# Reciprocal ahead of the maximum, and one more group of B rows spread by TensorE in the first step

**Profiler page.** One profiled execution on the slowest core, in us unless ns is written; L12 is line 12 of the kernel. 1 busy time (PEld: TensorE's weight loads), 2 busy tenths in 40 slices (PEclk: granted clock), 3 DMA queues, 4 the chain that ended last, 5 costly groups with the idle time before them and its releaser, 6 DMA issues. The chain is left out here.

```text
span 414.8 us, 5308 instructions; the slowest of 8 cores (412.4 to 414.8 us)
## 1 busy us (share of the span) xinstructions
PE 373.7 (90%) x1646; PEld 247.3 (60%) x1646; DVE 344.6 (83%) x374; ACT 275.8 (66%) x636; POOL 291.1 (70%) x190
## 2 busy tenths in 40 slices
PE   8927999999999999999999978899899999988896
PEld 4514565566565665656656656687466555646675
DVE  2489989999999999999999999994666787567824
ACT  3598499498498498498588678642856455435543
POOL 2058999999999999999999798774344455413300
PEclk9966999999999999999999989899999999999999
DMA  5489299199398099189077679100800000000000
GB/s 105 143 209 265 51 253 270 33 217 272 82 244 254 6 213 267 31 216 261 34 187 237 197 216 284 53 1 5 275 2 0 2 1 2 0 2 0 1 2 25
DMA packets 22903, 50.96 MB, mean 123 GB/s; under 512 B 3126, under 2 KB 11930, under 8 KB 22876
## 3 DMA queue, kind: packets, MB, share of 16 engines
q1 hardware_dynamic: 22876, 50.63, 45.2%
HBM read 48.99 MB, written 1.64 MB: 122 GB/s over the span
## 5 line engine op out<-in xcount | busy, mean ns | idle before, releaser
L323 POOL TENSOR_TENSOR hs<-hs,Cb 128x960 f32<-128x960 f32 (+1 forms) x96 | 180.7, 1911 | 13.3 <-DVE hs L627 11.7
L827 PE MATMUL psY<-hs,eye 128*128 128x320 f32 (+1 forms) x512 | 143.6, 429 | 0.0
L627 DVE TENSOR_TENSOR_SCAN hs<-dA,psB 128x960 f32<-128x960 f32 (+1 forms) x72 | 130.5, 1838 | 0.7 <-ACT dA L451 0.6
L827 PEld LDWEIGHTS psY<-hs,eye 128*128 128x128 f32 x512 | 98.8, 195 | 36.9 <-issue 4.1
L451 ACT ACTIVATE dA<-dt,A 128x319 f32<-128x319 f32 x184 | 86.5, 547 | 0.0
L607 DVE TENSOR_TENSOR psB<-Bb,psV 128x960 f32<-128x960 f32 (+1 forms) x70 | 67.7, 997 | 1.1
L1041 POOL TENSOR_TENSOR pr<-pr,rinv 128x512 f32<-128x512 f32 x32 | 33.3, 1042 | 41.9 <-DVE rinv L1487 41.8
L311 POOL TENSOR_TENSOR dB<-Bb,dtu 128x960 f32<-128x960 f32 x24 | 53.4, 2223 | 4.0 <-DMA Bb<-bc_rows 4.0
L627 DVE TENSOR_TENSOR_SCAN hs<-psB,dB 128x960 f32<-128x960 f32 x24 | 51.6, 2151 | 0.8 <-ACT psB L451 0.5
L1358 ACT ACTIVATE pr<-at_S,nmax 128x256 f32<-128x256 f32 x64 | 29.8, 474 | 18.7 <-DVE nmax L1481 18.7
L1493 DVE COPY prT<-at_T 128x512 f32<-128x512 f32 x32 | 22.0, 687 | 20.9 <-PE at_T L1128 20.8
(11 more groups left out here) (190 smaller groups left out, 515.5 us busy)
## 6 DMA issues: line engine op xcount, KB each, us to landing
Bb<-bc_rows SPq DMA_DIRECT2D x38, 480.0 KB, 8.4
Cb<-bc_rows SPq DMA_DIRECT2D x30, 480.0 KB, 12.6
Cb<-bc_rows SPq DMA_DIRECT2D x10, 384.0 KB, 11.4
Bb<-bc_rows SPq DMA_DIRECT2D x7, 160.0 KB, 9.9
big<-in_ip SPq DMA_DIRECT2D x8, 128.0 KB, 5.6
big<-in_cw SPq DMA_DIRECT2D x2, 512.0 KB, 6.4
wo<-in_wo SPq DMA_DIRECT2D x2, 512.0 KB, 6.4
G<-g_rows SPq DMA_DIRECT2D x2, 512.0 KB, 6.4
```

Of the source, the lines that this page charges most:

```text
L323: nc.gpsimd.tensor_tensor(hs[:, r, 0:n, t0:], hs[:, r, 0:n, t0:], Cb[:, U % 2, n0:n0 + n, t0:], ALU.mult).then_inc(z_done, 1)
L627: nc.vector.tensor_tensor_scan(hs[:, (U * NP + i) % HRING, 0:n].rearrange("p n t -> p (n t)"), decays, drive, 0.0, ALU.mult, ALU.add).then ...
L827: last = nc.tensor.matmul(psY[:, t0:T], eye[:], hs[:, (U * NP + i) % HRING, m, t0:], start=False, stop=(n0 + m == NS - 1))
```

**Old kernel.**

| | value |
|---|---|
| time, median of 3 runs | 418.68 us (418.33 to 419.35) |
| profiled execution, its own time | 416.65 us |
| span of its slowest cores in the trace | 414.8 us (cores 3, 4 and 7; the lowest 412.4 us) |
| mean granted clock of the cores | 0.975 to 0.979 |
| busy over the span | TensorE 90%, VectorE 83%, GpSimd 70%, ScalarE 66% |

**Reference program.**

```python
# four Mamba layers on the sequence [64 context tokens, 256 tokens] of each batch row
h = h + mamba_block(rmsnorm(h, norm_w[l]), ...)        # l = 0..3
#   dt, Bm, Cm = split(xi @ xp_w);  dA = exp(dt * A);  dBu = dt * Bm * xi
#   scan over time: h = dA * h + dBu;  y = sum over 16 states of h * C
# then one transformer block, 16 heads of 64
x = attn(ln(x), ln(x)) + x          # softmax(q k^T / 8) v, 256 x 256 scores for each head
x = attn(ln(x), context) + x        # 64 context tokens
x = geglu_ff(ln(x)) + x
```

**Change tried.** In the attention loop of VectorE, the reciprocal of head h is put ahead of the maximum of head h + 2. In the first Mamba step the rows of group 2 are no longer broadcast by DMA: TensorE spreads them first, into the PSUM tile psB1 that group 1 uses afterwards, and VectorE copies them out first. Before it spreads group 1, TensorE waits for that copy.

```diff
-SELECTED = (0, 1, 5)
+SELECTED = (2, 0, 1, 5)
...
+        def spread_bank(g):
+            return {0: psB[0], 1: psB[1], 2: psB[1], NG - 1: psY}[g]
...
                 if f == 0:
-                    b_rows(2)
                     c_rows(0)
                     c_rows(1)
                     b_rows(3)
...
-                pool.wait_ge(b_in[i % NG], 16 * (U + 1))
+                if i % NG not in SELECTED:
+                    pool.wait_ge(b_in[i % NG], 16 * (U + 1))
+                elif U > 0:
+                    pool.wait_ge(b_in[i % NG], 16 * U)
+                else:
+                    pool.wait_ge(b_copied, SELECTED.index(i % NG) + 1)
...
+            spread_out(2)
             spread_out(0)
             drive_spread(0)
             scan(0, 0)
...
             for g in SELECTED:
+                if g == 1:
+                    pe.wait_ge(b_copied, 1)
                 spread(g)
...
             for h in range(NH2):
+                inverse(h)
                 if h + 2 < NH2:
                     maximum(h + 2)
-                inverse(h)
                 if h >= 1:
                     probs_out(h - 1)
```

More of the change, by code:

```diff
@@ L583, in spread_out @@
                 dve.wait_ge(b_spread, k + 1)
-                nc.vector.tensor_copy(Bb[:, n0:n0 + n, :], flat(psY if g == NG - 1 else psB[g], n)).then_inc(b_copied, 1)
+                nc.vector.tensor_copy(Bb[:, n0:n0 + n, :], flat(spread_bank(g), n)).then_inc(b_copied, 1)
             def drive_spread(g):
@@ L805, in spread @@
             def spread(g):
+                dst = spread_bank(g)
                 for n in range(STARTS[g], STARTS[g] + SIZES[g]):
@@ L810, in spread @@
                     for a, z in zip(cuts, cuts[1:]):
-                        dst = psY if g == NG - 1 else psB[g]
                         last = nc.tensor.matmul(dst[:, a:z], eye[0:BC, n:n + 1].broadcast_to([BC, P]), F[0:BC, a - lo:z - lo],
```

**Outcome.** New time over old: 0.9924, so faster.

| | before | after |
|---|---|---|
| time, median of 11 runs each | 418.33 us (416.07 to 419.35) | 414.83 us (413.54 to 416.05) |
| ratio after / before, 95% interval | | 0.9924 [0.9903, 0.9945] |
| profiled execution, its own time | 416.65 us | 414.38 us |
| spans of its 8 cores | 412.4 to 414.8 us | 409.6 to 412.6 us |
| first scores of the attention phase, by core | 285.9 to 288.4 us | 286.0 to 289.0 us |

The ratio is worth 3.2 us, with an interval of 2.3 to 4.1 us. The last two rows cut each core's span at one instruction. The attention phase is 2.9 us shorter on every one of the 8 cores; the Mamba phase in front of it shows no gain.

The account below looks back on a forecast made before the run. TensorE was taken to set the pace in self attention, VectorE's order to bind the first step's scans. From 418.7 us, minus 2.4 us for attention, plus 0.2 us for the first step: 416.5 us, range 415.2 to 418.2 us.

Parts of the forecast that it names:

- The mechanism: Self attention: with the reciprocal first, normalisation starts about 0.9 us earlier, more than TensorE's 0.46 us wait, so TensorE runs through.
- this term: Attention phase: the reordering removes most of TensorE's 3.1 us of waits for the normalisation; gain about 2.4 us.
- the waits that would go, 2.7 us: Attention phase: TensorE's 3.1 us of waits in six places, of which 0.4 us at the very start stays.
- another 0.3 us: Attention phase: taken off the gain for a maximum that now comes later and for waits that return elsewhere.
- 0.6 us at the first transposes: Very start of attention: the 1.0 us wait shrinks only by the maximum, some 0.6 us.
- the small cost: First Mamba step: the spread of group 2 delays VectorE, mostly absorbed later; 0.2 us charged.
- VectorE's first scan slip by 1.0 us: First Mamba step: VectorE's first scan moves from 24.68 to about 25.7 us, as group 0 is spread after group 2.
- GpSimd's earlier drive: First Mamba step: GpSimd's first drive comes 2.7 us earlier but gains nothing, its scans being bound by VectorE's order.
- about 0.4 us ahead of a later scan: First Mamba step: the part of the 1.0 us delay that VectorE wins back before a later scan.
- 1.17 us as a fixed slack: Gate at 54.57 us: VectorE waits 1.17 us for TensorE, where the rest of its delay should vanish.
- the base: Whole kernel before the change: 418.7 us, the time from which the forecast sum starts.

**Why the prediction was right in kind and wrong in size.**

**What made the gain.** The kernel went from 418.33 to 414.83 us (ratio 0.9924 [0.9903, 0.9945]), and the cause is the reordering in the attention loop. It takes 2.9 us off the attention phase, on each of 8 cores (126.4 to 126.5 us before, 123.5 to 123.6 us after). With the reordering alone the kernel was 0.9934 [0.991, 0.9959] of before, with the spread by TensorE alone 1.0012 [0.9991, 1.0033].

**The mechanism was right.** The prediction said that the reciprocal stood behind a maximum that first had to wait for new scores, that TensorE's transposes waited for it over GpSimd, and that all of this would go. The trace shows it: TensorE's wait for the normalisation fell from 3.1 us in six places to 0.4 us in one, and a round of two heads from 3.75 to 3.25 us. The Trainium skill, "PSUM — Partial Sum Buffer", section "Engine vs sequencer instructions", says that VectorE's queue is a strict FIFO; the trace before agrees, where the reciprocal starts only at the end of the maximum (344.39 us) although the row sums that it reads had been written by 341.8 us.

**The step that failed is the size of this term.** The prediction took the waits that would go, 2.7 us, and took off another 0.3 us for a maximum that comes later and for waits that return elsewhere. Nothing of that sort came: of the two maxima of a round one still waits 0.29 us for its scores, the other comes some 0.1 us later without effect, and no other wait of TensorE grew. Moreover each round won 0.50 us where the wait shown was 0.46 us, so TensorE also lost a few hundredths around each wait, for a cause that is not shown. So it is 2.9 us and not 2.4 us. With the reordering applied to heads 16 to 31 only, the attention phase shortened by 2.1 us, where the four waits of that part add up to 1.9 us; the rest is 0.6 us at the first transposes, as predicted, and 0.2 us at the fourth head.

**The first step: the path to the small cost was right, its end only in part.** The prediction let VectorE's first scan slip by 1.0 us (measured 1.0 us; the norm with which the second Mamba step begins comes 1.05 us later), expected nothing from GpSimd's earlier drive (its next multiplication waits 2.6 us for the scan), let VectorE win back about 0.4 us ahead of a later scan, and charged 0.2 us, because the rest should vanish where VectorE waits 1.17 us for TensorE, at the gate at the end of the first step. The 0.4 us came: a wait of 0.43 to 0.47 us for ScalarE is gone on every core. Of the remaining 0.6 us not all vanished: in the mean the wait at the gate fell by 0.36 us, from 1.06 to 0.71 us. In the traces of three kernels without the spread (24 cores) and of two with it (16 cores), the first to the third norm of the Mamba phase takes 59.23 and 59.50 us: 0.3 us, with an interval of about -0.1 to 0.6 us, so the 0.2 us charged are not contradicted. The absorption is real: when extra matmuls filled TensorE's idle stretch, VectorE did not wait for TensorE at its gate any more, the wait for ScalarE stayed with and without the spread, and the spread then cost 1.1 us. But the prediction treated 1.17 us as a fixed slack, and it isn't one; that the total came out close is in part luck. Before, it is 1.81 us on core 0 and 0.45 us on core 1. These are the stretches of core 0 before:

```profile
core 0: us, PE busy (x) PEld busy (x) DVE busy (x) ACT busy (x) POOL busy (x), PEclk, DMA share, GB/s
...
34.00:36.00 2.00, 2.00 (x5) 1.35 (x4) 2.00 (x1) 1.14 (x4) 1.95 (x2) 0.50 1.04 263
36.00:38.00 2.00, 2.00 (x5) 1.23 (x4) 1.57 (x4) 2.00 (x5) 2.00 (x2) 0.50 1.00 241
38.00:40.00 2.00, 2.00 (x6) 1.34 (x6) 2.00 (x2) 1.98 (x4) 2.00 (x2) 0.73 0.87 228
```

And of core 1, in the same execution:

```profile
core 1: us, PE busy (x) PEld busy (x) DVE busy (x) ACT busy (x) POOL busy (x), PEclk, DMA share, GB/s
...
34.00:36.00 2.00, 2.00 (x5) 1.25 (x4) 2.00 (x2) 1.29 (x4) 2.00 (x2) 0.50 1.04 297
36.00:38.00 2.00, 2.00 (x8) 1.42 (x7) 1.56 (x3) 2.00 (x6) 2.00 (x2) 0.95 0.97 241
38.00:40.00 2.00, 2.00 (x9) 1.43 (x8) 2.00 (x2) 1.98 (x4) 2.00 (x2) 1.00 0.79 178
```

After 9.3 idle microseconds on core 0 and 10.0 on core 1, TensorE starts at about 33.3 us at half its clock (0.50, that is 1.2 GHz of 2.4), and on core 1 the clock is back some three microseconds earlier than on core 0. By how much TensorE is late follows from that, and with it how much of VectorE's delay is hidden. With TensorE's idle stretch filled by extra matmuls, the clock was 1.00 there and the wait was gone on all 8 cores. The Trainium skill, "TensorE: Matmul & The Clock Gate", part 1, has the idle array at 1.2 GHz and lets the moment of the rise vary from run to run. The level agrees with the 0.50 here; the moment varies here between the cores of one execution.

**The rest of the miss is the base, and the range was too narrow for it.** The range ran from 415.2 to 418.2 us around 416.5 us, and 414.83 us came. With both parts at the size that was found, 2.9 us less and 0.3 us more, the sum from 418.7 us would have been 416.1 us, still inside the range; so the size of the gain alone did not put the time outside. The prediction took the median of 3 runs, 418.68 us, as a firm base. The same kernel had a median of 418.33 us in 11 runs and of 417.38 us in 11 others, since the time is that of the slowest of 8 cores and scatters by 3 us. By the middle of the ratio the change is worth 3.2 us, 0.6 us more than the parts, and the interval of the ratio holds the parts (2.3 to 4.1 us). The mean span of the 8 cores scatters less: 413.6 us in 11 runs of the kernel before, 410.8 us in 5 runs of the reordering alone, 413.8 us in 11 runs of the spread alone, 411.1 us in 11 runs of the whole change. So by the mean of the cores the whole change is worth 2.5 us, 0.3 us less than the reordering alone, which is what the parts add up to. The runs of the whole change were not made beside the others; with that reserve, the 0.6 us are scatter of the slowest core, and no gain of the two parts together.

**What to carry to other kernels.**

In an engine that executes in program order, put what another engine is already waiting for ahead of what itself still has to wait, even if both are short; count the gain from the waits of the engine that sets the pace, and only in stretches where that engine is idle (four waits in the tail and two at the start held all of it, the thirteen heads in between nothing). Before a delay is written off against the wait of another engine, look at that wait on every core: one that comes from a lowered clock differs from core to core, here from 0.45 to 1.8 us. And where nothing returns that could be named, take the whole sum of the waits, not a rounded-down one. Where the time is that of the slowest of several cores, the mean span of the cores tells small effects apart that the time itself does not: here the median of one and the same kernel moved by almost 1 us between two sets of 11 runs.

**What the runs showed of the hardware.**

TensorE's clock also falls late in the Mamba phase. It does so at least once on every core of all seven traces, the first time between 243 and 261 us, but at different moments, and the time that is lost differs: the stretch from the last norm of the Mamba phase to the first scores takes 57.85 us at the least and up to 62.0 us. In six of the seven traces the slowest core is one where it took 0.7 us or more above the least; with the reordering alone the slowest core lost nothing there, but had reached its first norm 1.5 to 2.3 us after the others. In the run with the reordering of heads 16 to 31, that stretch took 57.85 us on core 3 and 60.6 us on core 4. The columns are those of the stretches above (busy us of PE, PEld, DVE, ACT and POOL, granted clock, DMA share, GB/s). Core 3:

```profile
261.00:264.00 3.00, 1.99 (x8) 1.44 (x8) 3.00 (x4) 2.33 (x6) 2.03 (x3) 1.00 0.00 0
264.00:267.00 3.00, 2.39 (x11) 2.13 (x12) 3.00 (x5) 1.76 (x4) 2.44 (x2) 1.00 0.00 0
267.00:270.00 3.00, 3.00 (x16) 2.64 (x15) 3.00 (x3) 0.51 (x1) 0.52 (x1) 1.00 0.00 0
```

Core 4:

```profile
261.00:264.00 3.00, 1.44 (x7) 1.28 (x8) 3.00 (x3) 1.75 (x5) 3.00 (x2) 0.99 0.00 0
264.00:267.00 3.00, 2.22 (x6) 1.32 (x5) 3.00 (x5) 1.25 (x3) 2.06 (x3) 0.50 0.00 0
267.00:270.00 3.00, 3.00 (x9) 2.37 (x8) 3.00 (x4) 1.85 (x4) 0.61 (x1) 0.50 0.00 0
```

TensorE had been idle for about half of the three microseconds ahead of the fall on core 4 (1.44 us busy), and for a third on core 3 (1.99 us busy). Then core 4 ran at 1.2 GHz for some seven microseconds, and did 9 matmuls from 267 to 270 us where core 3 did 16. Core 3 was busy for only 1.39 us from 255 to 258 us and kept 1.00, so the rows shown do not give the cause of the fall. And a fall need not cost anything: core 3 had one too, to 0.50 from 246 to 249 us, and still took the shortest time of all.

In the profiled execution after the change, cores 4 to 7 show a granted clock of 0.81 from 45 to 47 us, in the first step; cores 0 to 3 keep 1.00. From 43 to 45 us and from 47 to 49 us the four show 0.91 to 0.95, and TensorE was busy throughout. The step from the second to the third norm took 32.8 to 32.95 us on those four cores and 31.8 to 33.3 us on the others. The Trainium skill, "TensorE: Matmul & The Clock Gate", part 1, describes a peak-current limiter that takes a whole die to 13/16 of the clock and holds it while the load lasts. The value and the four cores of one die agree with that; the length does not, since here it was over after less than four microseconds although TensorE stayed busy, and the measurement decides.
